# Half-unit query loads, two units' first halves first, and the causal mask of one-head tiles moved from TensorE to VectorE

## The edit

Five things.

1. **Loads by half.** `load_q(u, c)` loads one half of a unit and waits only for the block that it comes from and, from unit 4 on, for the last exponential of the same half of the unit that had the slot. The plan asks for a half as soon as its block is stored, and lets two loads follow each other at a distance (`LOAD_SPAN`, `LOAD_AHEAD`). The semaphore of a slot becomes one for each half.
2. **Order of sweep 1.** The first half of unit 1 comes before the second half of unit 0 (`S1_ORDER`). The steps `ln2b` and `z2T` of block 1 move from the plan to the end of `start_items`, ahead of the first tile.
3. **Mask on VectorE.** In a diagonal tile of one head (tile rows 2, 3, 6 and 7) the mask matmul is left out. In place of the reduce, `tensor_tensor_reduce` adds a mask that lies in SBUF (`hide`) to the tile, writes the sum to `masked`, and takes the maximum. In the program that is two instructions, which the order names `ISA masked,mx<-s1p,hide` and `ISA mx`. Diagonal tiles of two or four heads keep their matmuls.
4. **Sign.** The maxima are no longer negated when they are taken; GpSimd multiplies them by -1 ahead of the split.
5. **Constants.** The mask is a further 128 columns of `const`; VectorE builds `hide` from it and 384 zeros ahead of `causal16`.

```diff
+LOAD_SPAN, LOAD_AHEAD = 4.2, 5.0
+LOWEST = -3e38
+    c[:, C_HIDE:C_HIDE + P] = np.where(j[:, None] < j[None, :], HIDE, 0.0)
+def s1_order():
+    whole = range(N1)
+    out = [(0, t) for t in range(N1_HALF)] + [(1, t) for t in range(N1_HALF)]
+    out += [(0, t) for t in range(N1_HALF, N1)] + [(1, t) for t in range(N1_HALF, N1)]
+    return out + [(u, t) for u in range(2, UNITS) for t in whole]
-LOAD_STEP, STORE_STEP, MAX_STEP = 6.0, 3.0, 2.5
+LOAD_STEP, STORE_STEP, MAX_STEP = 6.0, 7.0, 2.5
-    out += [("job", "kT", 0), ("post", "kT", 0)]
+    out += [("job", "kT", 0), ("post", "kT", 0), ("do", "ln2b", 1), ("job", "z2T", 1), ("post", "z2T", 1)]
...
+    def load(self, j):
+        if j == 0:
+            halves = [(1, 0)]
+        elif j == 1:
+            halves = [(0, 1), (1, 1), (2, 0), (2, 1), (3, 0), (3, 1)]
         else:
+            halves = [(u, j % 2) for u in range(GROUPS * (j // 2), GROUPS * (j // 2 + 1))]
+        for u, c in halves:
+            self.load_half(u, c)
+
+    def load_half(self, u, c):
+        last = LAST_ST[u - SLOTS, c] if u >= SLOTS else 0
+        if self.n_st < last:
+            self.at(self.pe + .5, lambda: self.load_half(u, c))
+        elif last and self.exp_end[last - 1] > self.pe:
+            self.at(self.exp_end[last - 1], lambda: self.load_half(u, c))
+        elif self.load_end > self.pe + LOAD_AHEAD:
+            self.at(self.load_end - LOAD_AHEAD, lambda: self.load_half(u, c))
+        else:
+            self.items.append(("sp", "load_q", u, c))
+            self.load_end = max(self.load_end + LOAD_SPAN, self.pe + LOAD_STEP)
+            self.q_at[u, c] = self.load_end
...
-        self.pe += heads * (width / 2400 + .005 + (.058 if diagonal else 0))
-        self.red_end.append(self.on_dve(self.pe + HAND, .09 + heads * width / 960))
+        self.pe += heads * (width / 2400 + .005 + (.058 if diagonal and heads > 1 else 0))
+        self.red_end.append(self.on_dve(self.pe + HAND, (.18 if diagonal and heads == 1 else .09) + heads * width / 960))
...
-            def load_q(u):
-                sp.wait_ge(q_stored, 2 * 16 * PARTS * (u // GROUPS + 1))
+            def load_q(u, c):
+                sp.wait_ge(q_stored, 16 * PARTS * (2 * (u // GROUPS) + c + 1))
                 if u >= SLOTS:
-                    sp.wait_ge(exp_done, LAST_ST[u - SLOTS])
-                if u:
-                    load_half(u, 0)
-                load_half(u, 1)
+                    sp.wait_ge(exp_done, LAST_ST[u - SLOTS, c])
+                load_half(u, c)
...
                     last = mm(ps[:, e * width:(e + 1) * width], queries[:, h0 + e, at:at + P],
-                              k_sb[0:ROWS, b, lo:lo + width], start=True, stop=not diagonal)
-                    if diagonal:
+                              k_sb[0:ROWS, b, lo:lo + width], start=True,
+                              stop=not diagonal or heads == 1)
+                    if diagonal and heads > 1:
                         last = mm(ps[:, (e + 1) * width - P:(e + 1) * width], causal16[:, :],
...
-                v.tensor_reduce(dst, s1p[n % 3][:, 0:heads * width].rearrange("p (e w) -> p e w", e=heads),
-                                axis=AX.X, op=ALU.max, negate=True).then_inc(s1_free, 1)
+                if diagonal and heads == 1:
+                    v.tensor_tensor_reduce(masked[:, n % 3, 0:width], s1p[n % 3][:, 0:width], hide[:, BLK - width:BLK],
+                                           1.0, LOWEST, ALU.add, ALU.max, dst).then_inc(s1_free, 1)
+                else:
+                    v.tensor_reduce(dst, s1p[n % 3][:, 0:heads * width].rearrange("p (e w) -> p e w", e=heads),
+                                    axis=AX.X, op=ALU.max).then_inc(s1_free, 1)
...
+            v.memset(hide[:, 0:BLK - P], 0.0)
+            v.tensor_copy(hide[:, BLK - P:BLK], const[:, C_HIDE:C_HIDE + P])
...
-                g.tensor_copy(parts[:, 0, :, :, :], negative).then_inc(pool_chain, 1)
+                g.tensor_scalar(whole[:, :, :, :], largest, -1.0, None, ALU.mult).then_inc(pool_chain, 1)
```

More of the change, by code:

```diff
@@ L90 @@
 ST_UPTO = [sum(t[0] <= s for t in ST) for s in range(len(GROUP))]
-LAST_ST = {u: max(n for n, t in enumerate(ST) if GROUP[t[0]][1] == u) + 1 for u in range(UNITS)}
+LAST_ST = {(u, c): max(n for n, t in enumerate(ST) if GROUP[t[0]][1:3] == (u, c)) + 1
+           for u in range(UNITS) for c in range(2)}
 def max_count(u, part):
@@ L214, in store @@
         self.items.append(("sp", "store_q", j))
-        self.stored += 1
-        if j % 2 == 1:
-            self.at(self.pe + STORE_STEP, lambda: self.load(j // 2))
-    def load(self, b):
-        if b == 0:
-            self.items.append(("sp", "load_q", 0))
-            self.q_at[0][1] = self.pe + LOAD_STEP
-        for u in range(max(1, 4 * b), 4 * b + 4):
-            if u < SLOTS:
-                self.load_unit(u)
-            else:
-                self.wait_slot(u)
-    def wait_slot(self, u):
-        if self.n_st >= LAST_ST[u - SLOTS] and self.loaded == u:
-            self.at(self.exp_end[LAST_ST[u - SLOTS] - 1], lambda: self.load_unit(u))
-        else:
-            self.at(self.pe + .5, lambda: self.wait_slot(u))
-    def load_unit(self, u):
-        self.items.append(("sp", "load_q", u))
-        self.q_at[u] = [self.pe + LOAD_STEP] * 2
-        self.loaded = u + 1
+        self.at(self.pe + STORE_STEP, lambda: self.load(j))
+    def load(self, j):
[3 more added lines that the diff above has]
+            halves = [(0, 1), (1, 1), (2, 0), (2, 1), (3, 0), (3, 1)]
+        else:
+            halves = [(u, j % 2) for u in range(GROUPS * (j // 2), GROUPS * (j // 2 + 1))]
[13 more added lines that the diff above has]
+            self.q_at[u, c] = self.load_end
     def maxima(self, u, part):
@@ L257, in s1_ready @@
             return None
[L258 removed]
+        if (u, int(late)) not in self.q_at or 2 * b + late not in self.k_at:
             return None
         free = self.red_end[n - 3] + .1 if n >= 3 else 0.0
[L261 removed]
+        return max(free, self.q_at[u, int(late)], self.k_at[2 * b + late])
     def run_s1(self):
         n = self.n_s1
[L265 removed]
+        u, t = S1_ORDER[n]
         tb, lo, width, h0, heads, diagonal = S1[t]
         self.items.append(("s1", n, u, t))
[L268 to L269 removed]
+        self.pe += heads * (width / 2400 + .005 + (.058 if diagonal and heads > 1 else 0))
+        self.red_end.append(self.on_dve(self.pe + HAND, (.18 if diagonal and heads == 1 else .09) + heads * width / 960))
         self.n_s1 += 1
@@ L365, in build @@
     def build(self):
-        self.chain(PRO_STEPS[5:], 1, self.pro_finished, 3.0)
+        self.at(0.0, lambda: self.load(0))
+        self.chain(PRO_STEPS[7:], 1, self.pro_finished, .7)
         while True:
@@ L432, in macaron_program @@
         causal16 = sb("causal16", [P, P], bf16)
+        hide, masked = sb("hide", [P, BLK]), sb("masked", [P, 3, BLK])
         wr, wi = sb("wr", [P, D]), sb("wi", [P, D])
@@ L488, in macaron_program @@
         x_loaded = [sem(f"x_loaded{j}") for j in range(BLOCKS)]
-        q_loaded = [sem(f"q_loaded{n}") for n in range(SLOTS)]
+        q_loaded = [[sem(f"q_loaded{n}_{c}") for c in range(2)] for n in range(SLOTS)]
         max_loaded = [sem(f"max_loaded{n}") for n in range(SLOTS)]
@@ L1104, in max_parts @@
                 if part == 2:
-                    negative, parts, rest = mx[:, m, :, :, :], m_parts, m_rest
+                    largest, whole, parts, rest = mx[:, m, :, :, :], m_whole, m_parts, m_rest
                 else:
-                    negative = mx[:, m, part:part + 1, :, :]
-                    parts, rest = m_parts_half, m_rest_half
+                    largest = mx[:, m, part:part + 1, :, :]
+                    whole, parts, rest = m_whole_half, m_parts_half, m_rest_half
                 if splits[0]:
```

29 lines of the change are left out of this document (14 added, 15 removed).

## The computation

```python
x = x + 0.5 * ffn(layernorm(x))     # fft, a product with a complex 128x128 matrix, real part of the ifft, + bias
x = x + attn(layernorm(x))
x = x + 0.5 * ffn(layernorm(x))
# attn: 16 heads of 8; keys and values are shared by all heads
latent = x @ Wc_down
q = (latent @ Wq_up).reshape(4, 1024, 16, 8)
k, v = split(latent @ Wkv_up)                       # 8 and 8 wide
att = where(causal, einsum('bthd,bsd->bhts', q, k) / sqrt(8), -inf)
y = einsum('bhts,bsd->bthd', softmax(att), v).reshape(4, 1024, 128) @ Wc_proj
```

## Baseline

| | us |
|---|---|
| median of three executions | 613.35 (612.7 to 616.88) |
| the profiled execution | 620.68 |
| its span, first to last instruction | 618.9 |
| TensorE busy | 587.8 (95%) |
| VectorE busy | 478.8 (77%) |
| ScalarE busy | 382.3 (62%) |
| GpSimd busy | 106.2 (17%) |

### One profiled run, no edit

How to read it: one execution, slowest core, us unless ns; L and a number is a source line. 1 busy time by engine, 2 the same in 40 slices (tenths; PEclk the granted TensorE clock), 3 DMA queues, 4 the chain that set the end, 5 groups by cost and what they waited for, 6 DMA issues and landing times.

```text
span 618.9 us, 13337 instructions
## 1 busy us (share of the span) xinstructions
PE 587.8 (95%) x5181; PEld 329.0 (53%) x5181; DVE 478.8 (77%) x1186; ACT 382.3 (62%) x834; POOL 106.2 (17%) x383
## 2 busy tenths in 40 slices
PE   7776999999999999999999999989999999999998
PEld 6653665645454555555454655544555555453347
DVE  3652899997889889988988998965889988884113
ACT  2323147476767677766767786755776775776851
POOL 4212121200021424010311323100002130100200
PEclk8868999999999999999999999996999999998999
DMA  6011110011010010011010100110010100000000
GB/s 179 7 39 60 80 50 2 3 55 40 13 38 4 23 62 4 19 55 51 3 40 16 52 18 4 32 63 28 3 39 3 57 1 20 3 2 2 18 1 20
DMA packets 16978, 18.68 MB, mean 30 GB/s; under 512 B 2427, under 2 KB 14555, under 8 KB 16915
## 3 DMA queue, kind: packets, MB, share of 16 engines
q1 hardware_dynamic: 16243, 17.47, 8.3%
q10 hardware_dynamic: 672, 0.36, 0.2%
HBM read 11.90 MB, written 5.24 MB: 28 GB/s over the span
## 4 chain that ended last, share of the span: by engine, by line
PE 79%; ACT 7%; DVE 4%; DMA 4%; issue 3%; POOL 1%; SPq 1%; ACTq 0%; DVEq 0%
PE o_ps L764 21%; PE s1p L714 20%; PE st L738 19%; ACT probs L858 5%; PE st L742 5%; PE s1p L717 4%; PE misc L644 4%; PE st L750 3%; DMA q_sb<-mT 2%; ACT z L840 1%; PE misc L639 1%; PE misc L674 1%; DVE mx_pair L1027 1%; DMA x_sb<-in_x 1%; DMA q_parts_dram<-q_parts 1%
## 5 line engine op out<-in xcount | busy, mean ns | idle before, releaser
L858 ACT ACTIVATE probs<-st 128x512 f32<-128x512 f32 (+2 forms) x640 | 309.1, 564 | 150.3 <-PE st L742 98.4
L1027 DVE TENSOR_REDUCE mx_pair<-s1p 128x1 f32<-128x512 f32 (+3 forms) x432 | 261.1, 659 | 54.9 <-PE s1p L714 39.9
L714 PE MATMUL s1p<-k_sb,q_sb 72*128 72x512 bf16 (+3 forms) x768 | 224.2, 335 | 7.4 <-issue 4.6
L738 PE MATMUL st<-q_sb,k_sb 75*128 75x512 bf16 (+3 forms) x768 | 219.9, 331 | 8.5 <-ACT probs L858 3.1
L764 PE MATMUL o_ps<-probs,v_sb 128*32 128x512 f32 (+3 forms) x1536 | 147.3, 502 | 0.0
L714 PEld LDWEIGHTS s1p<-k_sb,q_sb 72*128 72x128 bf16 x768 | 74.5, 101 | 84.7 <-DVE mx_pair L1027 30.5
L1027 DVE TENSOR_REDUCE mx<-s1p 128x2 f32<-128x256 f32 (+2 forms) x192 | 104.1, 593 | 18.3 <-PE s1p L717 17.3
L738 PEld LDWEIGHTS st<-q_sb,k_sb 75*128 75x128 bf16 x768 | 74.0, 99 | 80.7 <-ACT probs L858 35.3
L742 PE MATMUL st<-causal,ident 128*128 128x128 bf16 x512 | 102.6, 223 | 0.0
L717 PE MATMUL s1p<-ident,causal 128*128 128x128 bf16 x512 | 102.1, 224 | 0.0
L764 PEld LDWEIGHTS o_ps<-probs,v_sb 128*32 128x32 f32 x1536 | 40.7, 110 | 68.5 <-issue 60.9
(11 more groups left out here) (115 smaller groups left out, 360.1 us busy)
## 6 DMA issues: line engine op xcount, KB each, us to landing
q_sb<-q_parts_dram SPq DMA_DIRECT2D x31, 288.0 KB
q_parts_dram<-q_parts SPq DMA_DIRECT2D x24, 128.0 KB
x_sb<-in_x SPq DMA_DIRECT2D x8, 256.0 KB, 4.6
out<-out_sb SPq DMA_DIRECT2D x8, 256.0 KB, 2.3
q_sb<-mT SPq DMA_DIRECT2D x14, 24.0 KB
const<-in_consts SPq DMA_DIRECT2D x1, 320.0 KB, 5.0
q_sb<-q_parts SPq DMA_DIRECT2D x5, 32.0 KB
q_sb<-q_parts ACTq DMA_DIRECT2D x4, 32.0 KB
```

The source lines that it names most:

```text
L714: last = mm(ps[:, e * width:(e + 1) * width], queries[:, h0 + e, at:at + P], k_sb[0:ROWS, b, lo:lo + width], start=True, stop=not diagonal)
L738: last = mm(ps[:, e * w:(e + 1) * w], k_sb[0:ROWS_MAX, b, P * ki:P * ki + P], q_sb[0:ROWS_MAX, slot, c, h0 + e, first:BLK], start=True, st ...
L858: nc.scalar.activation(probs[:, s % PROBS, h0:h0 + per, 0:w], st[n % 3][:, 0:per * w].rearrange("p (e w) -> p e w", e=per), ACT.Exp, scale ...
L1027: v.tensor_reduce(dst, s1p[n % 3][:, 0:heads * width].rearrange("p (e w) -> p e w", e=heads), axis=AX.X, op=ALU.max, negate=True).then_inc ...
```

## On the chip

Change in run time: -1.4%.

The changed kernel's median is 606.56 us, beside 614.72 us for the kernel before on the same chip: ratio 0.9859, 95% interval 0.9818 to 0.9899. That is inside the range and on the forecast side, with 8 us in place of 16. The profiled execution has a span of 606.2 us (607.99 in all). The executions of the kernel before lie between 610.7 and 622.0 us over all chips, the longer ones at a lower mean granted clock, and its one profile (620.68) is of a long one.

What follows compares the result with a forecast made beforehand. TensorE was taken to bound the middle, with VectorE close behind and bound or starved in the start. From the median, 613.35 - 8 (masks) - 6 (start) - 2.5 (pacing) = 596.9, forecast 597 us, range 586 to 610.

Steps and rivals of the forecast that it cites:

- Mask matmuls, the term -8 for 14 units: Behind the start: 13.0 us of TensorE mask matmuls saved, plus 2.8 for fillers and 2 for late tiles, giving -8 us.
- the 31.9 that the prediction named as a sign: Sign that the forecast is right: units in the middle take near 31.9 us each.
- With so little slack some tiles will be late: I put 2 us for it: Middle: VectorE keeps 0.88 us of slack per unit, so late tiles cost 2 us, a chosen figure.
- VectorE's 0.10: One-head diagonal tiles: masked maximum plus read costs VectorE 0.10 us more than a plain reduce, 1.6 us per unit.
- The rule that the prediction weighed against the change: VectorE's masked maxima: waiting for an empty pipe would make the addition 0.14 us, the time about 3 us longer.
- Half rate: Rival: the masked maximum on VectorE runs at half rate, about 700 us; chance 0.09, shared with e above 0.26.
- Fillers, 2.8: Middle, maxima of units 4, 5 and 9: 48 new filler matmuls of 0.058 us cost TensorE 2.8 us.
- Pacing, -2.5 against the median, -9.3 against the profile: Unit 10's maxima: half loads no longer issued together remove TensorE's idle 2.5 us and, in the profile, 6.8 at low clock.
- I take it that the median runs have the wait and not the long low clock: Unit 10's maxima: assumes 6.8 us of the profile's 7.33 above the median is low clock, so pacing is worth -2.5.
- Start, -6: Start: less VectorE idle (8.3 us, 2 more after) minus 3.2 and 1 gives -6 us, between -3 and -11.
- The sign "near 103": Sign that the forecast is right: unit 1's maxima sent near 103 us instead of 113.87.
- a start that gives nothing: Rival case: the start's 6 us don't come, 603 to 606 us; chance 0.13 together with pacing failing.

Runs made afterwards that it cites:

- pacing_only: Kernel before plus half loads with pacing and the changed kernel's sign and constants edits; old sweep 1 order, masks on TensorE, old charges: 609.78 us, ratio 0.9891.
- loads_own_costs: Changed kernel with all masks on TensorE, plain reduces and the plan charges of the kernel before: 605.51 us, ratio 0.9843.
- masks_back: costs_measured with the masks of one-head tiles back on TensorE (0.058 each in the plan), plain reduces charged 0.07: 606.34 us, ratio 0.9835.
- costs_measured: Changed kernel with the plan charging 0.08 us for a masked and 0.07 for a plain maximum beyond its columns: 597.17 us, ratio 0.9695.
- charge_135: Changed kernel with the plan's charge for a masked maximum at 0.135 us instead of 0.18: 605.46 us, ratio 0.9835.
- costs_same: Changed kernel with the plan charging a masked maximum 0.09 us, as much as a plain one: 599.38 us, ratio 0.973.
- no_fillers: Changed kernel without the 48 filler matmuls at the maxima of units 4, 5 and 9: 608.79 us, ratio 0.9894.
- mask_old_order: Kernel before with one-head masks on VectorE and the negation on GpSimd; order, loads and plan costs as before: 611.73 us, ratio 0.9926.
- loads_new_order: Changed kernel with one-head masks back on TensorE and plain reduces; its order, loads, fillers and plan costs kept: 619.73 us, ratio 1.007.

## Looking back

### Why the prediction was right in direction and too large

Direction and range held; the size was twice what came. By the medians of the runs the pacing gave 6.7 us (pacing_only), the start 3 (loads_own_costs), and the masks on VectorE with their charge nothing (0.9843 to 0.9859, intervals overlapping), where the prediction had 2.5, 6 and 8. So the range held partly by luck: with the 2.5 us that it gave the pacing, the time would have been near 611. Its steps:

- **Mask matmuls, the term -8 for 14 units.** Right as a mechanism and a size where the plan charges near the trace: masks_back to costs_measured is 0.9835 to 0.9695, 1.4% or 8.6 us (10.0 by the rests 496.4 and 486.4). From unit 1's to unit 9's maxima costs_measured takes 253.50 us, 31.7 a unit, about the 31.9 that the prediction named as a sign; masks_back takes 259.32 (365.62 - 106.30). (What else lies in that stretch depends on the order: charge_135 takes 260.97 there and costs_same 253.00, with the same rest.) In the changed kernel next to nothing was left: 32.55 us a unit where the kernel before takes 32.57, and a rest of 495.4 against 496.7 in loads_own_costs.
- **The step that failed: "With so little slack some tiles will be late: I put 2 us for it".** The price was sought on the chip's VectorE. (The 30.5 us of waits beside which it was chosen are the whole span's; between the maxima of units 1 and 9 they are 17.0.) It lay in the order: the 0.18 stands in the diff of the change, and the prediction gave it no term. From costs_measured to the changed kernel the same work takes 0.9859 - 0.9695 = 1.6%, 10 us, more, and the two differ only in what the plan charges for maxima (8 us of it by the masked charge alone, costs_same) and in the fillers that follow from it (540 against 464), of which no_fillers found 48 without a price. This is twice the 0.6 and 0.8% by which two other orders came out worse, and it goes on with the charge, to 1.011 at 0.27. The order is laid out for late maxima, so TensorE's stream has sweep 2 tiles and fillers where sweep 1 tiles could stand; on the chip VectorE then waits (24.9 us against 15.9), and TensorE's weight loads wait for ScalarE (52.9 against 34.5). That the charge costs the time is shown; that it does so by this placing is read from the waits, not tested by itself.
- **VectorE's 0.10.** It was 0.014. The rule that the prediction weighed against the change (the Trainium skill, VectorE: DVE Perf Modes, section The DRAIN you can't avoid), that the next operation waits for an empty pipe, doesn't fit this trace when it is taken alone: the read and the next maximum start together, 0.08 us ahead of the end of the maximum before. The same section adds that an operation which isn't held starts earlier, and with that the trace agrees.
- **Half rate.** Not so: 685 ns against 680 for 512 columns. This agrees with the wording of the Trainium skill's rule on two sources in SBUF (Vector Engine (DVE) Microarchitecture Reference, Points that are easy to get wrong), since one source here lies in PSUM.
- **Fillers, 2.8.** No price of them can be seen (no_fillers).
- **Pacing, -2.5 against the median, -9.3 against the profile.** The trace bears out the 9.3 (9.1 measured there), and by the median pacing_only gave 1.1%, 6.7 us. "I take it that the median runs have the wait and not the long low clock" was wrong: mask_old_order's profile, at 610.86 us just below that kernel's median, has the same order of loads, the same 9.07 us wait, and behind it a clock of 0.65 in 14.55 us (0.53 in the kernel before).
- **Start, -6.** VectorE's idle fell as said, the load came at 51.5, and unit 1's maxima went at 108.28 in loads_own_costs and 107.30 in costs_measured, 5.6 and 6.6 us earlier. (The sign "near 103" doesn't follow from the prediction's own terms: 113.87 - 8.3 - 2 + 3.2 = 106.8.) Part came back later, which the prediction put at 1 us: the rest is 496.7 us in loads_own_costs and 493.4 in pacing_only, 3.3 more. By the medians the start is worth 0.5% (0.9891 to 0.9843), within the intervals. In the changed kernel the maxima went at 110.77, and the clock from 60.5 to 66.5 was 0.50, where the prediction had 2 us coming back.

The sum with 7 for the pacing, 3 for the start and 9 for the masks is 19 us, which is costs_measured (the steps are read from the same runs, so the sum is no test of them); less the 10 of the charge it is the 8 to 9 that came. That the kernel with another number in the plan took the forecast's 597 us is luck in part, since its terms are not the prediction's. Of the rivals, none happened; the one that did wasn't among them, although the time came out beside the 603 to 606 us of a start that gives nothing. What stays open: why an order with a truer cost can come out 0.6 to 0.8% slower, and why the low charge was better even for a dear tile.

### What to carry to other kernels

Where a planner sets a static order, its charges are part of the change: hold each new charge against the trace (here 0.18 against 0.08) and price an overcharge as lost order, even for an engine with time to spare. Undo a bundle part by part under charges that suit each part, since a part judged in an order made for another (loads_new_order, 1.007) looks worse than it is (loads_own_costs, 0.984). And ask of a piece in the chain of waits whether its engine really stood idle, before paying to remove it.

### What was not expected of the hardware

- An accumulator read of one column and one-element writes on VectorE run beside the maxima: 59 to 83 ns each in the listing, 0.01 to 0.02 us a tile in the distance of starts. A write of 128 columns (165 ns) ahead of a masked maximum adds 0.08 us, one of 256 (272 ns) 0.21.
- The start isn't steady from one execution to the next. The changed kernel and no_fillers have the same instructions up to unit 1's maxima, which were sent at 110.77 and 115.43; between 90 and 106 us the granted clock was 1.00 in the one and 0.79 in the other. A difference of a few us there, read from single profiles, is no finding.
